# Turning every second duo of the attention right behind the first, into a bank of the side jobs

## The diff under test

The turn of the second duo becomes the first entry of every step's job list, so that it is issued right behind the first turn and goes to one of the three rotating banks. ScalarE copies it before it empties its first side job. VectorE, where the copy is its own, now makes it directly behind the maxima, ahead of the urgent jobs and of the inverted row sums; in the first three images ScalarE makes the copy in one step more than before. Beside that the last band's projection is split, its first half of the channels multiplied as soon as that half has been copied, and some more warm-up transposes stand in the first image's clustering.

```diff
         jobs[g] = lead + mixed + end
-        if not jobs[g] or jobs[g][0][0] in ("mean", "sums"):
-            jobs[g] = alone.get(g, []) + jobs[g]
+        jobs[g] = alone.get(g, []) + jobs[g]
...
 def copier(g):
-    return "act" if g < SS * (B - 1) and CHUNKS <= g % SS < MEAN1 and g % SS != COSINES[1] - 1 else "dve"
+    return "act" if g < SS * (B - 1) and CHUNKS <= g % SS < MEAN1 else "dve"
...
         @block.scalar
-                for job in mine[0:1]:
-                    empty(job)
                 if copier(g) == "act":
                     for img, d in turned[1:2]:
                         copy_turned(img, d)
+                for job in mine[0:1]:
+                    empty(job)
...
         @block.vector
                     maxima(img, d)
+                second = duos(g - TURN)[1:2] if copier(g) == "dve" else ()
+
+                def copy_second():
+                    for img, d in second:
+                        copy_turned(img, d)
+
+                by_itself = [job for job in JOBS[g] if job[0] == "turn"]
+                if by_itself:
+                    copy_second()
                 urgent = [job for job in JOBS[g] if ...]
...
                     for job in early:
                         empty(job)
-                    copy_second()
+                    if not by_itself:
+                        copy_second()
...
         @block.tensor
                 elif kind == "proj":
                     b, t = job[2:]
+                    final = img == B - 1 and b == NBAND - 1
+                    if final and t == 0:
+                        other = "proj", img, b, 1
+                        pe.wait_ge(s_on.sem, s_on.at(img, 3 * b + 1))
+                        emptied(ORDERED[INDEX[other] - 3])
+                        for u, tile in ((0, ps), (1, psX[INDEX[other] % 3])):
+                            mm(tile[:, 0:BAND], pt_s[:, 0, HC * u:HC * u + 128], ochan[:, 0, :], start=True, stop=False, ...)
                     pe.wait_ge(s_on.sem, s_on.at(img, 3 * (b + 1)))
-                    for e in range(2):
+                    for e in range(1 if final else 0, 2):
...
                         pe.wait_ge(s_cn2.sem, 1)
-                        warm(8)
+                        warm(13)
...
                 elif kind == "pixels":
+                    if img == 0:
+                        warm(4)
...
                     if c == 0 and f == 0:
+                        if img == 0:
+                            warm(4)
```

More of the change, by code:

```diff
@@ L1089, in _ @@
                 own = [job for job in JOBS[g] if emptier(job) == "dve" and job not in urgent]
[L1090 to L1094, removed]
                 early = [job for job in own if job == JOBS[g][0]]
@@ L1166, in fill @@
                     b, t = job[2:]
+                    final = img == B - 1 and b == NBAND - 1
[4 more added lines that the diff above has]
+                        for u, tile in ((0, ps), (1, psX[INDEX[other] % 3])):
+                            mm(tile[:, 0:BAND], pt_s[:, 0, HC * u:HC * u + 128], ochan[:, 0, :], start=True, stop=False,
+                               skip_group_check=True)
                     pe.wait_ge(s_on.sem, s_on.at(img, 3 * (b + 1)))
-                    for e in range(2):
-                        last = mm(ps[:, 0:BAND], pt_s[:, e, HC * t:HC * t + 128], ochan[:, e, :], start=(e == 0), stop=(e == 1))
+                    for e in range(1 if final else 0, 2):
+                        last = mm(ps[:, 0:BAND], pt_s[:, e, HC * t:HC * t + 128], ochan[:, e, :], start=(e == 0), stop=(e == 1),
+                                  skip_group_check=final)
                 elif kind == "mean":
```

## The program it belongs to

```python
def _L0_conv_ref(x, W1, b1, Wv, bv, W2, b2, alpha, beta):
    val, xq = conv1x1(x, Wv, bv), conv1x1(x, W1, b1)
    ...                                   # heads and 2x2 folds
    sim = jax.nn.sigmoid(beta + alpha * jnp.einsum('bmc,bnc->bmn', cn, xn))
    sim = sim * one_hot(argmax(sim, axis=1))
    agg = jnp.einsum('bmn,bnc->bmc', sim, vf) + center_values
    agg = agg / (mask.sum(axis=-1, keepdims=True) + 1.0)
    out = jnp.einsum('bmn,bmc->bnc', sim, agg)
    ...
    return conv1x1(out, W2, b2)

def _L1_conv_ref(x, qkv_w, qkv_b, proj_w, proj_b, bias_table):
    ...                                   # q (scaled), k, v; k and v padded by 3
    attn = jnp.stack([einsum('bhdyx,bhdyx->bhyx', q, k_shifted(i)) for i in range(49)], axis=2)
    attn = softmax(attn + bias_table, axis=2)
    out = sum(attn[:, :, i] * v_shifted(i) for i in range(49))
    return einsum('bcyx,oc->boyx', out, proj_w) + proj_b

x = x + _L0_conv_ref(_gn(x), ...)
x = x + _L1_conv_ref(_gn(x), ...)
```

## Where the time went without the edit

| | before |
| --- | --- |
| time, median of 3 runs | 971.83 us (969.62 to 972.47) |
| profiled execution: time, span of its slowest core | 970.02 us, 968.0 us |
| TensorE busy | 897.9 us (93%) |
| VectorE busy | 647.3 us (67%) |
| ScalarE busy | 603.3 us (62%) |
| GpSimd busy | 334.1 us (35%) |
| granted TensorE clock of the cores | 0.981 to 0.996 |
| the turn's matmuls, 1176 of them | 183.2 us busy |
| ScalarE's copies of turned probabilities | 208, 595 ns each |
| VectorE's copies of turned probabilities | 88, 673 ns each |

### Its profile

The page is one execution under the profiler, slowest core; times in us unless marked ns, Lnnn a source line. Parts: engine busy times, 40 slices in busy tenths (PEclk is TensorE's granted clock), DMA queues, the critical chain, the costliest instruction groups (busy, mean ns, idle before and its releaser), DMA issues.

```text
span 968.0 us, 28610 instructions; the slowest of 8 cores (962.4 to 968.0 us)
## 1 busy us (share of the span) xinstructions
PE 897.9 (93%) x10800; PEld 609.1 (63%) x10800; DVE 647.3 (67%) x2229; ACT 603.3 (62%) x1987; POOL 334.1 (35%) x244
## 2 busy tenths in 40 slices
PE   1898889999999999999999999999999999999997
PEld 1566556666665656676666665666667575766664
DVE  5475487655866787656776667956685667566674
ACT  4262387556567668556667668665665756666675
POOL 4131024277522022366633012337642202333343
PEclk8699999999999999999999999999999999999999
DMA  8104212120222222212214041212024031122241
GB/s 181 36 10 106 45 36 54 42 66 19 55 64 54 69 63 69 55 32 54 51 28 88 23 115 32 60 35 56 8 49 80 16 72 33 47 56 63 55 88 30
DMA packets 58863, 53.16 MB, mean 55 GB/s; under 512 B 10196, under 2 KB 55960, under 8 KB 58728
## 3 DMA queue, kind: packets, MB, share of 16 engines
q1 hardware_dynamic: 57380, 50.64, 22.8%
q10 hardware_dynamic: 1348, 0.71, 0.4%
HBM read 31.11 MB, written 20.28 MB: 53 GB/s over the span
## 4 chain that ended last, share of the span: by engine, by line
PE 75%; DVE 7%; ACT 7%; issue 5%; DMA 3%; POOL 1%; SPq 1%; ACTq 0%; DVEq 0%; POOLq 0%
PE bank L1331 13%; PE bank L1212 11%; PE bank L1155 10%; PE bank L1317 9%; PE bank L1169 8%; PE bank L1294 7%; PE bank L1163 6%; PE bank L1270 3%; ACT prob L648 3%; ACT probT L657 2%; ACT sq L683 2%; DMA xbuf<-in_x 2%; PE bank L1239 1%; DVE msc L826 1%; DVE probT L834 1%
## 5 line engine op out<-in xcount | busy, mean ns | idle before, releaser
L648 ACT ACTIVATE prob<-msc,nmx 128x196 f32<-128x196 f32 x588 | 263.4, 451 | 18.4 <-DVE nmx L826 10.2
L612 POOL TENSOR_TENSOR prob<-prob,rden 128x784 f32<-128x784 f32 x85 | 127.0, 1495 | 372.8 <-DVE rden L1074 372.8
L657 ACT ACTIVATE probT<-bank 112x512 f32<-112x512 f32 x208 | 123.8, 595 | 191.7 <-PE bank L1331 191.4
L826 DVE CUSTOM_DVE_ANT_0 msc<-bank,bmask 128x196 f32<-128x196 f32 x588 | 177.1, 356 | 63.4 <-PE bank L1317 61.6
L1331 PE MATMUL bank<-id_s,prob 128*112 128x128 f32 x1176 | 183.2, 280 | 13.5 <-ACT probT L657 12.5
L1331 PEld LDWEIGHTS bank<-id_s,prob 128*112 128x112 f32 x1176 | 125.8, 134 | 67.5 <-issue 52.4
L580 POOL TENSOR_TENSOR nrm<-nrm,nhalf 112x16 f32<-112x16 f32 x46 | 134.7, 2944 | 67.6 <-DVE nrm L1013 67.6
L1155 PE MATMUL bank<-xband,qk_s 96*128 96x448 f32 x336 | 139.7, 540 | 0.0
L1317 PE MATMUL bank<-kpad,qwin 32*64 32x196 f32 x2352 | 132.9, 336 | 2.0 <-DVE nmx L826 1.2
L1212 PE MATMUL bank<-wq,xtok 97*112 97x288 f32 x448 | 123.3, 415 | 3.4 <-ACT vst L711 1.7
L1294 PE MATMUL bank<-probT,vring 112*32 112x64 f32 (+1 forms) x4704 | 101.7, 223 | 13.3 <-DVE probT L834 8.9
(11 more groups left out here) (139 smaller groups left out, 1069.3 us busy)
## 6 DMA issues: line engine op xcount, KB each, us to landing
vring<-value_map SPq DMA_DIRECT2D x256, 73.5 KB
value_map<-vst SPq DMA_DIRECT2D x56, 168.0 KB
out<-xbuf SPq DMA_DIRECT2D x56, 168.0 KB, 2.1
xbuf<-in_x SPq DMA_DIRECT2D x12, 672.0 KB, 5.9
xbuf<-in_x SPq DMA_DIRECT2D x4, 336.0 KB, 7.2
mask_scratch<-in_table SPq DMA_DIRECT2D x48, 1.5 KB
wq<-in_w1t ACTq DMA_DIRECT2D x2, 192.0 KB
mask_scratch<-bmask SPq DMA_DIRECT2D x1, 294.0 KB
```

The source lines that it names most:

```text
L612: nc.gpsimd.tensor_tensor(four, four, rden[:, k % 2, :, None].broadcast_to([128, 4, NK]), ALU.mult)\
L648: last = nc.scalar.activation(prob[:, n % PROBS, j, 0:NK], msc[:, n % SCORED, j, :], ACT.Exp, bias=nmx[:, n % SCORED, j:j + 1], scale=-1.0 ...
L657: nc.scalar.activation(probT[:, d % 2, 0:m], turned_bank(img, d)[0:KA, 0:m], ACT.Copy).then_inc(s_trs[d % 2].sem, 1)
L826: last = nc.vector.tensor_tensor_reduce(out=msc[:, n % SCORED, j, :], in0=psS[j][:, NK * (n % 2):NK * (n % 2) + NK], in1=bmask[:, pair, :] ...
```

## On the chip

The kernel now needs 0.71% less time.

The changed kernel took 966.64 us in the median of 10 runs, the kernel before 973.25 us beside it; the ratio is 0.9929, with a 95% interval of 0.9913 to 0.9946. So it is about 7 us faster. (The medians here and in the experiments take in single disturbed executions, without which they would be up to 1.4 us lower; the ratios leave these out.)

The account below looks back on a forecast made before the run. TensorE was taken to bound the kernel, busy 93% of the span from the first scores to the end; 20 us of waits off and 11 us on made about 9 us faster: 963 us, 954 to 973 in 8 of 10 cases.

Parts of the forecast that it names:

- The second turn no longer waits for the first one's bank: At the second turn, TensorE's waits for ScalarE's copy, 12.5 us before the change, go; counted as 11 us off.
- VectorE copies ahead of its side jobs: In the attention, most of the 8.9 us of waits for VectorE's copy of the second duo go; counted as 7 us.
- In late steps without other side jobs: Last image: copy ahead of the reciprocal makes the next turn about 1.1 us later in ten steps, some with slack; 8 us.
- The side banks are short in steps with several short jobs: Third job after the second turn waits for its bank, some 0.3 us late in a dozen steps; 3 us on.
- The split last projection and the warm-ups: The projection's early half fills the 1.0 us wait before it; warm-up transposes may give another microsecond at the start.
- The strongest way to end slower: Division delayed in nearly all 37 last-image steps, side banks stalling in most cluster steps: some 27 us against 20, giving 979 us.

## Looking back

### Why the prediction was right, and which of its terms were not

Forecast were 963 us, 9 us less than before, from 20 us of waits removed and 11 us of new ones; measured were 966.64 us against 973.25 us, ratio 0.9929 (0.9913 to 0.9946). The direction and the mechanisms of the bank and of the late steps were right, three terms were of the wrong size, and one cost was missed.

The main cause: the bank of its own for the second turn takes TensorE's wait for the first turn's copy away, and about two thirds of the total gain are given back by VectorE's copy standing ahead of the reciprocal and the pooled sums. With that copy moved back behind them and the bank kept, the kernel took 953.29 us (ratio 0.9793); with the bank undone as well, 968.37 us. So the bank is worth about 15 us, the rest of the change about 5 us, and the early copy costs about 13 us. (With the bank, VectorE's copy also comes ahead of its first side job; no run parts these two.)

An image has 37 steps, counted from 0; how often the granted clock fell is counted in one profiled execution of each kernel. The terms of the forecast, one by one:

- *The second turn no longer waits for the first one's bank: 11 us.* Right in mechanism, too small. The 12.5 us, in 26 waits, are gone from the trace, and come back as 12.6 us when the bank is undone. The bank is worth more than its waits, about 15 us by the medians and 13 us by the lengths of the steps and the end, though it brings waits of its own (named below). Part of that is the clock: in step 33, behind the mean of layer 1's input, the granted clock fell in 16 of 24 cases (three images, eight cores) with both parts undone and in 1 of 24 with the bank alone, and each fall cost 1.3 to 1.7 us; 4.3 us of the bank's worth lie in this step. Why the clock holds there with the bank is not shown, as TensorE waits 1.32 us for VectorE's copy with it and without it.
- *VectorE copies ahead of its side jobs, so 7 us of the attention's waits go.* This step failed. The waits did go, from 8.9 us to none that the list shows (2.1 us of them because ScalarE copies in one step more), but with the bank in place hardly any time goes with them: with the late copy they are 5.1 us, and of the steps that hold them step 33 is 0.37 us longer in each of three images; one more, step 4 of the first image, by some 0.8 us, but its length changes with the clock. And what the copy now stands ahead of was not only side jobs that could wait. In step 8 of the first three images, where the next image's centres begin, it delays the pooled sums, for which TensorE waited 1.4 to 2.0 us instead of 0.4 to 0.8 us. Behind that, in 10 of 24 cases, the granted clock fell to 0.76 or 0.77 in step 9, which took 7.0 us instead of 5.47 us; it fell in 2 cases with the copy moved back everywhere and in none before. The early copy costs 5.1 to 5.6 us in those two steps, 5.4 us by the times (958.71 us with the copy moved back in the late steps alone, 953.29 us with it moved back everywhere). The prediction had no term for this.
- *In late steps without other side jobs the copy delays the reciprocal, GpSimd's division and the next turn by 1.1 us each: 8 us.* Right in mechanism; that the size fits is in part luck. The turn waited 1.02 us for GpSimd in seven late steps, where the forecast had ten; six of them got longer, steps of 2.48 us became 3.53 us, and the last image's steps 27 to 35 got 5.8 us longer in all. With the copy moved back in these steps alone the kernel took 958.71 us, 7.9 us less. The remainder is the end behind the last scores, 15.6 to 15.7 us then and 17.0 to 19.6 us in the changed kernel, where the granted clock fell on five of eight cores; that was not foreseen.
- *The side banks are short in steps with several short jobs: 3 us.* About right in size, in fewer and longer waits than forecast: three of 0.9 us, 2.6 us in all. With a new wait of 0.6 us for VectorE in step 27, steps 27 and 29 got 1.36 us longer in each of three images, 4.1 us, of which 2.1 us came back in steps 30 and 31. The timeline of the changed kernel shows one of the three, an output job of layer 0 in step 29 waiting for ScalarE's copy of the second turn:

```profile
523.97 0.60 ACT L656 ACTIVATE probT<-bank 112x512 f32<-112x512 f32 x1
...
524.62 1.40 PE L1288 MATMUL bank<-xtok 128*128 128x336 f32 x4 [0.86 <-ACT probT L656]
```

- *The split last projection and the warm-ups: 2 us.* Borne out for the projection: with the bank and the copy's place undone the end is still about 0.9 us shorter than before (16.0 against 16.9 us). The attention then starts about 1 us earlier, but the cores differ by 3 us there, so what the warm-ups give is not shown. The rest of the change held two more things, for which there was no term: one more step of ScalarE's copies, worth 0.9 us in step 23, and ScalarE's copy ahead of its first side job, worth 0.6 us in step 24, both in each of three images. Together about 5 us were measured.

That the forecast came near the time is largely luck: terms missed in both directions, the early copy's own gain (7 us forecast, 1 to 2 us found) and its cost in steps 8 and 9 (5.4 us, not forecast) against the larger worth of the bank and of the rest. The strongest way to end slower, a stall in nearly all 37 steps of the last image, did not happen: where a step holds a side job of 1.5 us or so, the row of copy, reciprocal, division and turn fits into it, and those steps kept their lengths to 0.1 us, but for one that got 0.2 us shorter.

### What to carry to other kernels

A resource of its own for the second of two dependent uses was worth at least the wait that the list of waits shows, as long as the order of the engine that serves it stayed as it was: here the move of one 0.69 us copy ahead of a 0.17 us reciprocal cost about 13 us, nearly as much as the bank gained. Before a piece of work is moved ahead on an engine, look in the shortest steps and in the steps that begin a new chain for what stands behind it, and follow that to the engine that sets the end. A wait that vanishes from the list is time only if the step gets shorter, and a busy time that falls by 20 us can be mere overlap: compare the lengths of the steps.

### What the runs showed of the hardware that was not expected

Short waits cost more than their length, as the granted clock fell behind them. In the kernel before it did so in the step behind the mean of layer 1's input, in the second and third image: in the second, TensorE was busy for 2.28 us of 3.64 on the slowest core and then had a clock of 0.53 for 3.5 us, which made the step 8.58 us long instead of 6.91 us. Whether it falls differs from core to core at the same work (5 of 8 cores in that image). Nor did the wait of 1.32 us in it decide this alone: with the bank kept and the copy moved back, TensorE was busy for 2.32 us of the same 3.64 on the slowest core, behind the same wait, and the clock stayed at 1.00 there, as in 23 of 24 cases. In the changed kernel the clock no longer fell in this step, but in another, behind the longer wait for the pooled sums (10 of 24 cases, 7.0 us instead of 5.47 us).

The clock also fell at the very end of the changed kernel, on five of eight cores; in the kernel before its mean behind the last scores was 0.997 or more on every core. The stretches of its slowest core (us; busy time of TensorE, its weight loads, VectorE, ScalarE and GpSimd with counts; granted clock; DMA share and GB/s):

```profile
945.76:951.76 6.00, 5.66 (x97) 3.81 (x96) 3.07 (x10) 2.82 (x11) 2.44 (x2) 1.00 0.17 51
951.76:954.76 3.00, 1.43 (x36) 1.10 (x36) 0.78 (x2) 0.64 (x2) 1.49 (x1) 0.82 0.05 17
954.76:957.76 3.00, 2.74 (x30) 1.89 (x29) 0.42 (x1) 1.16 (x3) 0.00 (x0) 0.50 0.00 0
```

TensorE was busy for 1.43 us of three while the copy, the reciprocal and the division followed one another; the clock then stood at 0.50, the lower of its two levels (1.2 GHz). On that core the end took 19.6 us, on three cores that kept a clock of 1.00 it took 17.0 us. With the early copy in the late steps and the old bank it fell on four cores, to a mean of 0.82 to 0.91 behind the last scores; with the copy moved back, in all three ways, this mean was 0.96 or more on every core. The Trainium skill, "TensorE: Matmul & The Clock Gate", Part 1, tells of these two states, idle at 1.2 GHz and busy at 2.4 GHz; the trace agrees with its 0.50 and 1.00.

The same part says that dense matmuls on three or more cores of a die are held at 13/16 of the clock. The profiled execution of the changed kernel shows no such hold: with float32 matmuls on all 8 cores, TensorE busy for 93% of the slowest core's span, the granted clock was 0.977 to 0.995 in the mean of a core.
